# A graph stage and its experts' stage in one block, with the expert tiles listed in two parts

**Profile.** How to read it: one execution, slowest core, us unless ns; L and a number is a source line. 1 busy time by engine, 2 the same in 40 slices (tenths; PEclk the granted TensorE clock), 3 DMA queues, 4 the chain that set the end, 5 groups by cost and what they waited for, 6 DMA issues and landing times. The chain is left out here.

```text
span 1723.2 us, 30239 instructions
## 1 busy us (share of the span) xinstructions
PE 1392.5 (81%) x8621; PEld 849.0 (49%) x8621; DVE 1161.8 (67%) x4015; ACT 1031.5 (60%) x2013; POOL 999.5 (58%) x931
## 2 busy tenths in 40 slices
PE   2899999999999949999718777639998179999940
PEld 1343434333443327777515555416666157777730
DVE  5777777777777336999727766527775357777736
ACT  2277777767776626777516555437764067887834
POOL 5666676677652031777745777723777516666650
PEclk7599999999999969999859999869997589999985
DMA  6766757776754053342155655343431536666629
GB/s 206 203 209 179 211 173 222 219 224 201 230 172 136 20 147 93 113 114 75 47 166 170 195 189 191 126 141 125 146 110 49 193 127 230 227 238 231 225 79 278
DMA packets 180265, 285.64 MB, mean 166 GB/s; under 512 B 23076, under 2 KB 98600, under 8 KB 175144
## 3 DMA queue, kind: packets, MB, share of 16 engines
q1 hardware_dynamic: 154096, 227.23, 43.1%
q0 software_dynamic: 24064, 56.47, 9.8%
q10 hardware_dynamic: 1976, 0.42, 0.1%
HBM read 178.01 MB, written 105.76 MB: 165 GB/s over the span
## 5 line engine op out<-in xcount | busy, mean ns | idle before, releaser
L1394 POOL DMA_INDIRECT y_d<-e_ys,e_goal x312 | 335.2, 1074 | 210.1 <-DVE e_ys L1462 127.8
L472 DVE CUSTOM_DVE_ANT_0 a_junk<-a_s,a_nm 128x512 bf16<-128x512 f32 x512 | 333.6, 686 | 143.8 <-PE a_s L576 143.3
L387 ACT ACTIVATE a_pt<-a_s 128x512 f32<-128x512 f32 x512 | 277.2, 595 | 158.1 <-PE a_s L597 157.6
L1446 DVE TENSOR_TENSOR e_h_low<-e_h_full,e_h_high 128x512 fp32r<-128x512 f32 x234 | 162.0, 692 | 72.9 <-ACT e_h_full L1508 72.9
L576 PE MATMUL a_s<-a_ks,a_qs 48*128 48x512 f32 x512 | 192.1, 580 | 8.9 <-DVE a_parts L491 3.1
L1507 ACT ACTIVATE e_h_high<-e_ps_h,p_pack 128x512 fp32r<-128x512 f32 x234 | 163.5, 699 | 33.7 <-PE e_ps_h L1545 33.6
L927 POOL DMA_INDIRECT xs_d<-f_xo,f_slot_i x128 | 124.2, 970 | 71.8 <-DVE f_slot_i L1155 36.8
L1508 ACT ACTIVATE e_h_full<-e_ps_h,p_pack 128x512 f32<-128x512 f32 x234 | 164.0, 701 | 0.0
L1720 POOL DMA_INDIRECT xs_d<-g_xo,g_slot_i x128 | 124.8, 975 | 41.3 <-issue 36.4
L607 PE MATMUL a_ps_c<-a_pt,a_va 128*32 128x512 f32 x1024 | 136.5, 604 | 0.0
L597 PE MATMUL a_s<-a_nm,a_eye_less 64*128 64x512 bf16 x512 | 131.0, 390 | 0.9
(11 more groups left out here) (294 smaller groups left out, 3177.7 us busy)
## 6 DMA issues: line engine op xcount, KB each, us to landing
p_pack<-split_d SPq DMA_DIRECT2D x39, 1026.5 KB, 5.4
qk_d<-a_parts SPq DMA_DIRECT2D x96, 256.0 KB, 3.2
e_xs<-xs_d SPq DMA_DIRECT2D x78, 260.0 KB, 3.4
p_pack<-split_d SPq DMA_DIRECT2D x39, 513.5 KB, 3.8
a_adj_i<-adj SPq DMA_DIRECT2D x16, 1024.0 KB
a_qs<-qk_d SPq DMA_DIRECT2D x64, 192.0 KB, 4.0
a_ks<-qk_d SPq DMA_DIRECT2D x64, 192.0 KB, 4.9
adjT_d<-a_adjT SPq DMA_DIRECT2D x16, 512.0 KB, 6.4
```

The lines of the kernel that those rows point to most:

```text
L387: nc.scalar.activation(pt[:, m], s2[hh][:], ACT.Exp).then_inc(exp_done, 1)
L472: nc.vector.tensor_tensor_reduce(out=junk[:, n % 4], in0=s1[bank["scores", u, j]][:], in1=mask_of(u // GROUPS)[:, qt], scale=1.0, scalar=- ...
L1394: g.indirect_dma_start(y_d, bass.IndirectOffsetOnAxis(goal[:, h, t:t + 1], 0), ys[:, h, t], None).then_inc(y_out[h], 16)
L1446: v.tensor_tensor(h_low[:, h, f], h_full[:, h, f], h_high[:, h, f].bitcast(F32), ALU.subtract).then_inc(low_sb, 1)
```

**Old kernel.**

| | before |
|---|---|
| time, median of 3 | 1722.9 us |
| the profiled execution: its time, its span | 1725.23 us, 1723.2 us |
| PE, DVE, ACT, POOL busy | 81%, 67%, 60%, 58% |
| `after_attention`, TensorE's last product of it | about 861.8 us |
| e0, TensorE at work | about 896 to 1113 us |
| `relations`, TensorE's last product of it | about 1349 us |
| e1, TensorE at work | about 1386 to 1658 us |

**Reference program.**

```python
x = x + _L0_gnn_ref(_layernorm(x), adj, ...)     # attention over the graph, then a feed-forward
x = x + _L0_ffn_ref(_layernorm(x), ...)          # top 2 of 8 experts, gelu
x = x + _L1_gnn_ref(_layernorm(x), ..., adj, ...)  # sum over neighbours, times a weight per relation
x = x + _L1_ffn_ref(_layernorm(x), ...)          # top 2 of 8 experts, relu
# one mixture (the second), for every token:
gate_scores = jnp.einsum('bsd,ed->bse', x, Wg) + bg
topk_scores, topk_idx = jax.lax.top_k(gate_scores, 2)
topk_probs = jax.nn.softmax(topk_scores, axis=-1)
for e in range(8):
    h = relu(x @ W1[e].T + b1[e]); y = h @ W2[e].T + b2[e]
    out = out + combine[..., e:e + 1] * y
```

**Change tried.**

`experts` becomes a class, `Experts`, whose five methods (one per engine) hold the same instructions; `after_attention` and `relations` create it and call the methods at the end of their own programs, inside their own block. Its PSUM banks are those of the graph stage, and its buffers lie over arrays of it (`hT` in the first, `mask`, `part`, `y` and `aT` in the second). The list of tiles is made by `dve_soon` (the first 16 tiles, from the full tiles that 12 graphs give for certain) and `dve_rest` (the others). The exponential for the shares moves from the start of the experts to behind their loop. `listed` holds the list's operations for tiles lo to hi, each followed by a wait for its end, and `counted` makes the number of tiles of each expert. `dve_soon` is called in the graph loop, behind the placing of the 12th graph (at k == KNOWN + 4 in `after_attention`, at k == KNOWN + 5 in `relations`, which is changed in the same way and waits for `near_ps` ahead of `moe.sync`). In `after_attention` the input `x` is loaded straight into `rows`, and the buffer `x0` is gone.

```diff
+SOON = 16
+KNOWN = (SOON + 8) // 2
...
 class Places:
...
-    def dve_tables(self, dve, before, base):
...
+    def listed(self, own, lo, hi, weigh, offset):
...
+    def counted(self, own, base, less):
+        v, K = self.nc.vector, B * N // TILE
+        own.done(v.scalar_tensor_tensor(out=self.count[:], in0=base[:], scalar=float(-less), in1=self.caps[:], op0=ALU.add, op1=ALU.subtract))
...
+    def dve_soon(self, dve, own, base):
...
+        self.counted(own, base, TILE - 1)
+        own.done(v.tensor_tensor_scan(self.upto[:], self.ones[:], self.need[:], 0.0, ALU.mult, ALU.add))
+        own.wait()
+        self.listed(own, 0, SOON, self.need, 0.0)
...
+    def dve_rest(self, own, base):
+        v = self.nc.vector
+        v.tensor_copy(self.ends[:], base[:]).then_inc(self.ends_ready, 1)
+        self.counted(own, base, 0)
...
+        self.listed(own, SOON, MOE_TILES, self.need, self.taken[:, 0:1])
+        own.wait()
...
+class Experts:
...
+    def sync(self, sp, all_sent):
...
+        self.packs.load_first(sp, self.places)
+        all_sent(KNOWN)
+        for c in range(DEEP):
+            load(0, c)
+        self.places.sp_zero(sp)
+        after(0, SOON // DEEP - 1)
+        all_sent(B)
+        self.places.sp_zeroed(sp)
+        sp.wait_ge(self.places.table_ready, 2)
+        after(SOON // DEEP - 1, self.turns - 1)
...
+    def vector(self, dve, rest_of_places):
...
+        turned(0, 0)
+        turned(0, 1)
+        rest_of_places()
+        for f in range(hc):
+            low(0, 0, f)
+        step(0, 0)
+        with dve.Fori(0, self.turns) as i:
+            for c in range(1, 5):
+                step(i, c)
+        shares_made()
...
 def after_attention(...):
...
                 def load_x0(b):
                     if b >= X0:
-                        sp.wait_ge(x1_ready, b - X0 + 1)
-                    sp.dma_start(x0[:, b % X0], tiled(x, b)).then_inc(x0_in[b % X0], 16)
+                        sp.wait_ge(x0_plus, b - X0 + 1)
+                    sp.dma_start(rows[:, b], tiled(x, b)).then_inc(x0_in[b % X0], 16)
...
-                packs.load_first(sp, places)
-                places.sp_zero(sp)
-                for h in range(XO):
-                    sp.wait_ge(sent[h], SENDS * len(range(h, B, XO)))
-                places.sp_zeroed(sp)
+                def all_sent(n):
+                    for h in range(XO):
+                        sp.wait_ge(sent[h], SENDS * len(range(h, n, XO)))
+                moe.sync(sp, all_sent)
...
+                act.wait_ge(ff2_ps, B)
+                moe.scalar(act)
...
-                dve.wait_ge(slots, B)
-                own.done(v.tensor_tensor(gaps[:], top[:], top[:, :, 0:1].broadcast_to([P, B * NT, E_]), ALU.subtract))
-                places.dve_tables(dve, own, base)
+                    if k == KNOWN + 4:
+                        places.dve_soon(dve, own, base)
+                def rest_of_places():
+                    places.dve_rest(own, base)
+                    v.tensor_tensor(gaps[:], top[:], top[:, :, 0:1].broadcast_to([P, B * NT, E_]), ALU.subtract).then_inc(gaps_ready, 1)
+                moe.vector(dve, rest_of_places)
...
+                pe.wait_ge(y_ready, B)
+                pe.wait_ge(hT_sb, FC * B)
+                pe.wait_ge(zh_ready, B)
+                pe.wait_ge(xT_sb, B)
+                moe.tensor(pe, slots, B)
...
 def relations(...):
...
+                sp.wait_ge(near_ps, B)
+                moe.sync(sp, all_sent)
```

More of the change, by code:

```diff
@@ L748, in sp_zeroed @@
         sp.wait_ge(self.zeroed, 16 * (E_ + 2))
-    def dve_tables(self, dve, before, base):
[L752 to L759, removed]
+    def listed(self, own, lo, hi, weigh, offset):
+        v, J = self.nc.vector, hi - lo
+        each = [P, J, E_]
+        past, sums, row = self.past[:, :, 0:J], self.sums[:, :, 0:J], self.row[:, :, 0:J]
+        own.done(v.tensor_tensor(past[:, 0], self.js[:, 0:J].rearrange("p (j o) -> p j o", o=1).broadcast_to(each), wide(self.upto[:], each), ALU.is_ge))
@@ L760, in dve_tables @@
         own.wait()
-        own.done(v.tensor_tensor(self.count[:], base[:], self.caps[:], ALU.subtract))
+        own.done(v.tensor_tensor(past[:, 1], past[:, 0], wide(weigh[:], each), ALU.mult))
         own.wait()
-        K = B * N // TILE
+        own.done(v.tensor_reduce(sums, past, AX.X, ALU.add))
+        own.wait()
+        own.done(v.tensor_tensor(row[:, 1], self.js[:, 0:J], sums[:, 1], ALU.subtract))
+        own.done(v.tensor_scalar(self.idle[:, 0:J], sums[:, 0], float(E_), float(ROWS), ALU.is_ge, ALU.mult))
@@ new lines, in listed @@
+        own.wait()
+        own.done(v.tensor_scalar(row[:, 1], row[:, 1], offset, float(TILE), ALU.add, ALU.mult))
+        own.wait()
+        own.done(v.scalar_tensor_tensor(out=row[:, 1], in0=sums[:, 0], scalar=float(CAP), in1=row[:, 1], op0=ALU.mult, op1=ALU.add))
+        own.wait()
+        own.done(v.tensor_tensor(row[:, 1], row[:, 1], self.idle[:, 0:J], ALU.add))
+        own.done(v.tensor_scalar(row[:, 0], sums[:, 0], float(E_ - 1), None, ALU.min))
+        own.wait()
+        own.done(v.tensor_tensor(row[:, 1], row[:, 1], self.spare[:, lo:hi], ALU.min))
@@ new lines, in listed @@
+        own.wait()
+        v.tensor_copy(self.table[:, :, lo:hi], row).then_inc(self.table_ready, 1)
+        by_row = lambda x: x[:, lo * NT:hi * NT].rearrange("p (j t) -> p j t", t=NT)
+        at = slice(lo * NT, hi * NT)
+        own.done(v.tensor_copy(by_row(self.expert), row[:, 0].rearrange("p (j o) -> p j o", o=1).broadcast_to([P, J, NT])))
+        own.wait()
+        own.done(v.tensor_scalar(self.wrong[:, at], self.expert[:, at], 0.0, float(-B * N), ALU.is_gt, ALU.mult))
+        own.wait()
@@ L767, in dve_tables @@
         own.wait()
+    def dve_soon(self, dve, own, base):
+        v = self.nc.vector
+        dve.wait_ge(self.consts, 7)
+        for dst, src in ((self.caps, self.iota_e), (self.steps, self.iota_k), (self.js, self.iota_j), (self.spare, self.iota_l)):
+            own.done(v.tensor_copy(dst[:], src[:]))
+        own.done(v.tensor_copy(self.nowhere[:], self.iota_r[:].rearrange("p j t -> p (j t)")))
+        own.wait()
+        own.done(v.tensor_scalar(self.spare[:], self.spare[:], float(E_ * CAP), None, ALU.add))
+        self.counted(own, base, TILE - 1)
@@ L778, in dve_tables @@
         own.wait()
-        own.done(v.tensor_scalar(self.row[:, 1], self.row[:, 1], float(TILE), None, ALU.mult))
+        own.done(v.tensor_tensor(self.need[:, 0:E_ - 1], self.need[:, 0:E_ - 1], self.taken[:, 1:E_], ALU.subtract))
         own.wait()
-        own.done(v.scalar_tensor_tensor(out=self.row[:, 1], in0=self.sums[:, 0], scalar=float(CAP), in1=self.row[:, 1], op0=ALU.mult, op1=ALU.add))
+        own.done(v.tensor_tensor_scan(self.upto[:], self.ones[:], self.left[:], 0.0, ALU.mult, ALU.add))
@@ L789, in dve_tables @@
[L789 to L802, removed]
+DEEP = 4
+class Packs:
+    def __init__(self, c, nc, name, hc, pack_d):
+        self.pack_d = pack_d
+        self.pack = [c.enter_context(nc.sbuf_tensor(f"{name}pack{k}", [P, 4 * hc * P + hc + 1], F32R)) for k in range(DEEP)]
+        self.came = [c.enter_context(nc.semaphore(f"{name}came{k}")) for k in range(DEEP)]
+    def load(self, sp, places, k, tile):
+        e = sp.value_load(places.table[0:1, 0, tile], min_val=0, max_val=E_ - 1)
+        sp.dma_start(self.pack[k][:].bitcast(F32), self.pack_d[e]).then_inc(self.came[k], 16)
+    def load_first(self, sp, places):
+        sp.wait_ge(places.table_ready, 1)
+        for k in range(DEEP):
+            self.load(sp, places, k, slice(k, k + 1))
@@ new lines, with __init__ @@
+class Weights:
+    def __init__(self, c, nc, name, gaps, among):
+        sb = lambda n, s: c.enter_context(nc.sbuf_tensor(name + n, s, F32))
+        self.gaps, self.among = gaps, among
+        self.w = sb("w", [P, B * NT, 2])
+class Buffers:
+    def __init__(self, c, nc, name, hc):
+        sb = lambda n, s, d: c.enter_context(nc.sbuf_tensor(name + n, s, d))
+        self.h_full = sb("h_full", [P, 2, hc, TILE], F32)
+        self.h_high, self.h_low = sb("h_high", [P, 2, hc, TILE], F32R), sb("h_low", [P, 2, hc, TILE], F32R)
+        self.xs = sb("xs", [P, DEEP, NT, TAGGED], F32)
+        self.xT = sb("xT", [P, 2, 2, TILE], F32R)
+        self.yT = sb("yT", [P, 2, TILE], F32)
+        self.ys = sb("ys", [P, 2, NT, D], F32)
@@ new lines, with __init__, gpsimd, send @@
+class Experts:
+    def __init__(self, c, nc, name, hc, func, places, packs, weights, xs_d, y_d, identf, gaps_ready, banks, buffers):
+        self.nc, self.hc, self.func, self.places, self.packs, self.weights = nc, hc, func, places, packs, weights
+        self.xs_d, self.y_d, self.identf, self.gaps_ready = xs_d, y_d, identf, gaps_ready
+        H = hc * P
+        self.low_at, self.second_at, self.bias_1, self.bias_2 = 2 * H, H, 4 * H, 4 * H + hc
+        self.turns = MOE_TILES // 4 - 1
+        sb = lambda n, s, d: c.enter_context(nc.sbuf_tensor(name + n, s, d))
```

(237 more changed lines are left out.)

271 lines of the change are left out of this document (31 added, 240 removed).

**After the run.** Run time went down by 3.4%.

| | before | after |
|---|---|---|
| median time | 1721.68 us (4 runs) | 1662.81 us (1658.29 to 1665.72, 4 runs) |
| ratio | | 0.9662, 95% interval 0.964 to 0.9685 |
| profiled execution: time, span | 1725.23, 1723.2 us | 1662.6, 1660.8 us |
| PE, DVE, ACT, POOL busy | 81%, 67%, 60%, 58% | 84%, 70%, 62%, 59% |

The account below looks back on a forecast made before the run. The prediction saw time lost at two seams where only GpSimd and the queues work. Gains of 23 + 27 + 4 - 3 = 51 us gave about 1672 us, range 1657 to 1692.

Parts of the forecast that it names:

- 23 us at the first: First seam: first subtraction near 882 instead of 903.9 us, first store near 893 instead of 916.1, 23 us gained.
- 27 at the second: Second seam: tiles arrive near 1352 us, first subtraction about 1365 instead of 1392.2, 27 us gained.
- 4 for TensorE's lead: Second seam: TensorE already holds two tiles' first products by the first subtraction, some 4 us more gained.
- 3 off for the exponential: Exponential moved to the tail, with its table loads: 3 us taken off the gain.
- that the placing sends are not held up: First seam: GpSimd issues its placing sends back to back, waiting for nothing, and still ends near 885 us.
- the first store near 893: First seam: DVE some 6 us later, turned tiles 5, second list about 8; subtraction near 882, store 12.2 us later.
- the stage keeps its pace: First experts, after their first store: the stage goes on at its old pace; no gain counted.
- The strongest way to a slower kernel: Both seams: lists and early 4 MB loads slow placing sends beyond the gains, about 1735 us; slower by over 1%: 0.02.

Follow-up runs that it names:

- e0: Not a run: the first experts' stage, after `after_attention`; first to last store 210.9 us before, 205.9 us after.
- e1: Not a run: the second experts' stage, after `relations`; last placing send to its last store 302.4 us before, 274.1 us after.

**Why the prediction was right, and where a step of it missed.**

The main cause is shown. While GpSimd still sends the last graphs' rows to their slots (its placing sends; its later sends of results are called stores here), TensorE, ScalarE and the DVE now work on tiles whose rows are already in place. Making the load of the first tiles wait for all 16 graphs, and changing nothing else, put the time from 1662.8 to 1706.6 us: 43.8 of the 58.9 us hang on that one wait. The other 15 us stay with late rows. In the profile of that kernel the first store of the first experts (e0) starts 0.6 us earlier than before, e0's stores take 5.9 us less, and the stretch from the last placing send of `relations` to the last store of the second experts (e1) is 9.8 us shorter (292.6 against 302.4). These last microseconds fit a dropped block boundary: with the tile list late as well, the first row load follows the last placing send after 3.3 us at the first seam and 5.5 us at the second, where before it took 9.4 and 15.4 us through zeroed rows, barrier and a new block. The second list (of the tiles behind the first 16), which stands on the path when the rows are late, takes part of that back; with only the rows late it held the first subtraction of e0 for 3.2 us after its input was ready. How much the barrier alone is worth was not tried.

The forecast named this cause, and gave each seam a sum of its own: 23 us at the first, 27 at the second, 4 for TensorE's lead and 3 off for the exponential, 51 us in all. With the change at the first seam alone the kernel gained 31.6 us, at the second alone 29.3 us, and the two add to within 2 us of the whole. So the direction and the mechanism held; one step, that the placing sends are not held up, failed, and the sizes of several terms were off.

- First seam, the step that GpSimd issues its placing sends back to back, waiting for nothing, and still ends near 885: the last one ended at 888.7. The row that this was read from belongs to the last graph. Earlier in that stage, in the kernel before, GpSimd waits for the DVE's slots ahead of nearly every graph (13 waits, most of 1.1 us), so a list put between two graphs on the DVE reaches it. At the 13th graph it waited 3.56 us, in the kernel before 0.30. The last placing send starts at 887.8, 887.5 and 887.6 in three kernels with the early list, and at 884.0, 884.1 and 885.3 in three without an early list. The list is therefore not free at the first seam; at the second, where the DVE waits anyway, the stage from first load to last placing send did not grow (233.7 before, 232.5 us after).
- First seam, the first store near 893, with 23 us gained: it came at 889.0, 27.1 us earlier than before. The forecast's own figures, a first subtraction at 882 and 12.2 us from there to the store, give 894.2 and 21.9 us. The DVE finished its graphs 3.5 us later, not 6, and two turned tiles and the second list took 10.4 us, not 13, so the first subtraction came at 876.6. From there to the store 12.4 us passed, close to the 12.2 by luck: the first result lay ready after 9.9 us, at 886.5, and then waited for GpSimd's last placing sends. With that the bound changed hands: the first store follows the last placing send by one issue, so nothing that speeds up the first tile could gain more here, while the 3 us of the early list now count.
- First experts, the step that from there the stage keeps its pace: its stores took 205.9 us instead of 210.9, a gain that the forecast put at nothing. With only the first seam changed they took 205.7, with the rows late 205.0; with only the second seam changed, and with a first list made from all graphs, 209.2. By these profiles, one for each kernel, it goes with the list that is made from 12 graphs, which orders the tiles in another way than one from 16 or the old one. GpSimd's pauses between the stores add up to 48.6 us before and after; the stores themselves shrank, from 162.7 to 157.7 us. Of the 156, 34 ran longer than 1.0 us before and 28 after, every one of them beside a subtraction of the DVE into `e_h_low`. Whether the order of the tiles moves the two against each other was not tried, and the cause stays open.
- Second seam, 27 us: 27.2 us, counted from the first load of `relations` to the first subtraction (258.4 before, 231.2 after). Two sizes cancelled here: from the first weight load to the first tile turned it took 18.3 us, not 16, the last 6.2 of them spent by TensorE waiting for rows that were asked for 4.9 us behind the first weights; the turned tiles and the second list took 11.2 us, not 13.
- TensorE's lead, 4 us, for two tiles' first products made ahead of the first subtraction: from first subtraction to last store e1 took 277.7 us before and 275.4 after; 2.3 us.
- The exponential moved to the end of the experts, 3 us off: in the tail of e0 the two table loads and the exponential take 1.28, 1.28 and 0.63 us of ScalarE, but GpSimd's stores go on beside them with pauses of 0.3 us, and it is GpSimd that ends the stage. It cost no time there. In e1 it takes one table load and 0.63 us; GpSimd waited 2.15 us for the result behind it, where it had waited 1.70 for those ahead.

The forecast fell 8 us short. In the two profiles 4 us of that are the earlier first store, 5 us the shorter stores and 3 us the exponential that cost nothing; 2 us less of TensorE's lead and the scatter between executions take some of it back.

The strongest way to a slower kernel, that lists and early loads hold up the placing sends, exists in small: the sends of `after_attention` took 198.9 us instead of 195.5, those of `relations` 177.1 instead of 178.3 with 4 MB of weights loaded beside them.

A row of the trace has to be read with care here. With the rows late, the record of the last placing send of `after_attention` ends at 888.55 us, yet the load that waits for its rows is issued at 890.64, 2.1 us later; for the same sends in the kernel before, the trace gives 2.3 us from issue to landing as the middle value, where a record lasts 0.96. The Trainium skill, "Perfetto Trace Analysis", section "DMA Instruction — SWDGE (GPSIMD)", says that such a record ends when the last descriptor is written, not when the data has moved. The trace agrees: the middle landing comes some 1.3 us after the record's end.

**What to carry to other kernels.**

Where one stage sorts rows for the next, look for the part of the sorted data that is already settled before the last input: the first full tiles here, known after 12 of 16 graphs. Early bookkeeping and early weights showed no gain by themselves here (1706.6 us with them, 1706.9 without, both with late rows); the gain came from the load that they let start early, so find the wait that ends last at the seam and move that one. When a gap closes, name the engine that takes over the bound. At the first seam it is GpSimd's sends, and a list of 5.6 us on another engine's way then costs about 3 us there. At the second seam GpSimd still waits 13.0 us for the first result, so an earlier first tile could gain more.

**What the runs showed of the hardware.**

GpSimd issues an indirect send every 1.26 us when nothing holds it (0.96 us busy, 0.30 between), and at the same pace with 4 MB of weights being loaded beside it: 24 sends of the second seam's last three graphs, from 1305.90 to 1335.05 us, lie 1.27 us apart on average.

TensorE runs most of its first products at the first seam near the lower of its two clock levels, 1.2 and 2.4 GHz. Its granted clock was 0.52 of full speed from 846 to 866 us, where it was busy for 9.6 of 20 us, 0.61 from 865 to 880, where it was busy for 10.4 of 15, 0.94 from 880 to 886 and 1.00 from 886 to 906. The first expert product takes 0.78 us and the next ones 0.63, against 0.40 us some twelve microseconds later. The first store there comes when GpSimd is free, not when TensorE is done, so the slower products cost the kernel nothing at this seam.
